# Adapter splits, T sums and one weight combination moved between steps of two in-order engines

**Profile.** One profiled execution on the slowest core, in us unless ns is written; L12 is line 12 of the kernel. 1 busy time (PEld: TensorE's weight loads), 2 busy tenths in 40 slices (PEclk: granted clock), 3 DMA queues, 4 the chain that ended last, 5 costly groups with the idle time before them and its releaser, 6 DMA issues.

```text
span 1242.7 us, 15540 instructions
## 1 busy us (share of the span) xinstructions
PE 1183.0 (95%) x5676; PEld 991.0 (80%) x5676; DVE 926.6 (75%) x1499; ACT 524.5 (42%) x954; POOL 193.0 (16%) x205
## 2 busy tenths in 40 slices
PE   3689999999989999999999999999999999999998
PEld 2578888887878877888888788878887888888886
DVE  7686665764899999838777896577779938777876
ACT  7422222242644455535334463543435525343443
POOL 0143347100000007300000270000005500000000
PEclk9899999999999999999999999999999999999999
DMA  8558877764277579522333785133348731333663
GB/s 287 177 187 271 292 241 240 255 223 140 87 235 246 191 254 346 194 85 77 108 87 101 254 290 184 35 93 89 98 122 311 231 124 51 89 98 96 209 231 133
DMA packets 120111, 219.41 MB, mean 177 GB/s; under 512 B 11234, under 2 KB 61538, under 8 KB 114275
## 3 DMA queue, kind: packets, MB, share of 16 engines
q1 hardware_dynamic: 114658, 210.02, 51.7%
q0 software_dynamic: 5376, 8.40, 2.1%
HBM read 172.08 MB, written 46.30 MB: 176 GB/s over the span
## 4 chain that ended last, share of the span: by engine, by line
PE 75%; DVE 13%; ACT 5%; DMA 4%; issue 2%; SPq 1%; DVEq 0%; ACTq 0%
PE bank_d L1587 18%; PE bank_c L1587 18%; PE bank_a L1587 17%; PE bank_b L1587 10%; PE ps_base L1587 6%; PE ps_conv L1587 3%; DMA xa<-in_x_t 3%; DVE z_r L1028 2%; ACT z_r L731 1%; PE ps_ag L1632 1%; DVE w_r L1028 1%; DVE act L1434 1%; ACT ph_h L738 1%; DVE act_r L1028 1%; DVE x1t L1216 1%
## 5 line engine op out<-in xcount | busy, mean ns | idle before, releaser
L1587 PE MATMUL bank_d<-z_r,w_r 128*128 128x512 f32 x672 | 163.1, 392 | 3.1 <-DVE u L1508 3.1
L1587 PE MATMUL bank_c<-z_r,w_r 128*128 128x512 f32 x672 | 161.9, 390 | 3.3 <-DVE u L1488 3.2
L1587 PE MATMUL bank_a<-z_r,w_r 128*128 128x512 f32 x672 | 161.5, 389 | 0.0
L1587 PEld LDWEIGHTS bank_d<-z_r,w_r 128*128 128x128 f32 x672 | 127.0, 189 | 30.0 <-issue 3.5
L1587 PEld LDWEIGHTS bank_c<-z_r,w_r 128*128 128x128 f32 x672 | 125.8, 188 | 31.2 <-issue 5.3
L689 POOL DMA_INDIRECT low_raw<-in_lora_a,ia_u x96 | 96.7, 1007 | 330.1 <-DVE bg_r L1028 301.8
L1587 PEld LDWEIGHTS bank_a<-z_r,w_r 128*128 128x128 f32 x672 | 125.9, 188 | 26.0
L1028 DVE TENSOR_TENSOR w_r<-w_r 128x512 fp32r<-128x512 f32 x196 | 131.0, 685 | 0.1
L731 ACT ACTIVATE act_r<-act 128x512 fp32r<-128x512 f32 x140 | 88.2, 631 | 83.5 <-PE bank_c L1587 25.5
L1028 DVE TENSOR_TENSOR act_r<-act,act_r 128x512 fp32r<-128x512 f32 x140 | 97.4, 698 | 20.6 <-ACT act_r L731 20.2
L731 ACT ACTIVATE w_r<-w_r 128x512 fp32r<-128x512 f32 x196 | 110.9, 620 | 3.3 <-DMA w_r<-gate_up_scratch 3.3
(11 more groups left out here) (248 smaller groups left out, 1919.1 us busy)
## 6 DMA issues: line engine op xcount, KB each, us to landing
w_r<-gate_up_scratch SPq DMA_DIRECT2D x84, 512.0 KB, 3.8
wdn<-down_split_scratch SPq DMA_DIRECT2D x28, 1024.0 KB, 5.3
wdn<-down_split_scratch SPq DMA_DIRECT2D x28, 768.0 KB, 5.1
toep<-kernel_scratch SPq DMA_DIRECT2D x32, 512.0 KB, 4.4
xa<-in_x_t SPq DMA_DIRECT2D x8, 1024.0 KB, 9.0
x_scratch<-x1t SPq DMA_DIRECT2D x8, 1024.0 KB, 5.9
res<-x_scratch SPq DMA_DIRECT2D x8, 1024.0 KB, 5.7
out_x<-res SPq DMA_DIRECT2D x8, 1024.0 KB, 5.0
```

Of the source, the lines that this page charges most:

```text
L1587: last = pe.matmul(out, wk[a], xk[b], start=start and n == 0, stop=stop and n == total - 1, skip_group_check=more)
```

**Starting point.**

| what | value |
|---|---|
| time, median of 3 runs | 1244.17 us (1242.5 to 1244.18) |
| the profiled execution | 1244.55 us, span 1242.7 us |
| TensorE matmul busy | 1183.0 us, 95% of the span |
| VectorE busy | 926.6 us, 75% |
| ScalarE busy | 524.5 us, 42% |
| granted TensorE clock, whole span | 0.991 |

**Computes.**

```python
result = jnp.einsum('bsd,od->bso', x, base_weight) + base_bias
h = jnp.einsum('bsd,brd->bsr', x, lora_A_w[adapter_ids])
z = result + jnp.einsum('bsr,bor->bso', h, lora_B_w[adapter_ids])

a = z @ (gate_w * (gate_su @ gate_sv)).T
b = z @ (up_w * (up_su @ up_sv)).T
x = x + (silu(a) * b) @ (down_w * (down_su @ down_sv)).T
```

**Modification.** Three things are moved; nothing is added or left out. The T sums in `down`: T1 of pair p is made in step p + 2 (before: step p), and `hidden_sums` of the last pair in step 4 (before: step 0). The adapter splits of the next group are in steps 14, 27, 37 and 42 (before: 13, 21, 29, 37). The first pair of down's weights: VectorE makes C1 and the plain low parts where it did, and the other combinations with their low part after `hidden_sums`, the last thing in pair 0; ScalarE makes their high part in pair 1, ahead of `plain_high(1)`. For the other pairs C3, C2 and C4 come after the plain low parts.

```diff
-AT_STEPS = (13, 21, 29, 37)
+AT_STEPS = (14, 27, 37, 42)
-T4_STEP = 12
+SUMS_STEP, T1_STEP, T4_STEP = 4, 2, 12
@@ ScalarE, pair(g, p)
                     w_high(q + 3)
                     w_high(q + 4)
                     if g == 0:
+                        if p == 1:
+                            combined_high(0)
                         plain_high(p)
                         combined_high(p)
                     w_high(q + 5)
...
                 if g == 0 and p == 0:
                     plain_high(p)
-                    combined_high(p)
@@ VectorE
-            def split_down_pair(p):
+            def split_down_pair(p, plain=True, combined=True):
...
                 wait(dve, dw_out, 80 * p)
                 if p == 0:
                     dve.wait_ge(z_full, 8)
-                dve.tensor_tensor(c1, a21, a22, ALU.add).then_inc(dw_step, 1)
-                dve.tensor_tensor(c3, a11, a21, ALU.subtract)
-                dve.wait_ge(dw_step, 2 * p + 1)
-                dve.tensor_tensor(c2, c1, a11, ALU.subtract).then_inc(dw_step, 1)
-                dve.wait_ge(dw_plain_hi, p + 1)
-                low(dw_row[:, :, 1], raw[:, :, 0:2 * P], dw_row[:, :, 0]).then_inc(dw_split, 1)
-                dve.wait_ge(dw_step, 2 * p + 2)
-                dve.tensor_tensor(c4, a12, c2, ALU.subtract).then_inc(dw_made, 1)
-                low(dw_last[:, 1], a22, dw_last[:, 0]).then_inc(dw_split, 1)
-                dve.wait_ge(dw_hi, p + 1)
-                low(dw_comb[:, :, 1], dw_comb[:, :, 1].bitcast(F32), dw_comb[:, :, 0]).then_inc(dw_split, 1)
+                if plain:
+                    dve.tensor_tensor(c1, a21, a22, ALU.add).then_inc(dw_step, 1)
+                    dve.wait_ge(dw_plain_hi, p + 1)
+                    low(dw_row[:, :, 1], raw[:, :, 0:2 * P], dw_row[:, :, 0]).then_inc(dw_split, 1)
+                    low(dw_last[:, 1], a22, dw_last[:, 0]).then_inc(dw_split, 1)
+                if combined:
+                    dve.tensor_tensor(c3, a11, a21, ALU.subtract)
+                    dve.wait_ge(dw_step, 2 * p + 1)
+                    dve.tensor_tensor(c2, c1, a11, ALU.subtract).then_inc(dw_step, 1)
+                    dve.wait_ge(dw_step, 2 * p + 2)
+                    dve.tensor_tensor(c4, a12, c2, ALU.subtract).then_inc(dw_made, 1)
+                    dve.wait_ge(dw_hi, p + 1)
+                    low(dw_comb[:, :, 1], dw_comb[:, :, 1].bitcast(F32), dw_comb[:, :, 0]).then_inc(dw_split, 1)
@@ VectorE, pair(g, p)
                 if g == 0 and p == 0:
-                    split_down_pair(p)
+                    split_down_pair(p, combined=False)
...
                 if not last:
                     hidden_sums(g, p)
+                if g == 0 and p == 0:
+                    split_down_pair(p, plain=False)
@@ VectorE, down(g)
-                    if i == 0:
+                    if i == SUMS_STEP:
                         hidden_sums(g, PAIRS - 1)
-                    if i < PAIRS:
-                        n = PAIRS * g + i
-                        dve.wait_ge(act_split, STEPS * g + i + 1)
-                        dve.wait_ge(t2_made, n + 1)
-                        dve.tensor_tensor(hidden(g, 0, 0, i), hidden(g, 1, 1, i), t2s[:, i], ALU.subtract
+                    if T1_STEP <= i < T1_STEP + PAIRS:
+                        p = i - T1_STEP
+                        dve.wait_ge(act_split, STEPS * g + p + 1)
+                        dve.wait_ge(t2_made, PAIRS * g + p + 1)
+                        dve.tensor_tensor(hidden(g, 0, 0, p), hidden(g, 1, 1, p), t2s[:, p], ALU.subtract
                                           ).then_inc(t1_made, 1)
```

**After the run.** Run time went up by 0.53%.

The change made the kernel slower: 1251.51 us, median of 6 runs (1248.38 to 1252.87), against 1244.18 us (1242.5 to 1245.6); the ratio is 1.0053, 95% interval 1.004 to 1.0065. The profiled execution was the fastest of the six, 1248.38 us with a span of 1246.5 us. Its first block, which the change does not touch, was short in that execution. So the two traces are compared by stretches that start at the same instruction, and not by their spans.

The account below looks back on a forecast made before the run. The prediction took TensorE, busy for 95% of the span, to set the end. Its terms, +6.0 +1.7 -4.5 = +3 us, gave 1247.2 us, 0.24% slower, with a range of 1242.5 to 1251.

Parts of the forecast that it names:

- The old wait ahead of pair 1's second product: Start of pair 1: without pair 0's combinations ahead of it, 3.0 us of wait and 1.7 us of slow clock go.
- The stores of pair 0 then hold up pair 1: Pair 1's sixth product: new stall of about 9 us, net 6.0 us later, and another 1.7 us at half clock.
- The later order of C3, C2 and C4: Pair 1: these combinations stand behind the plain parts before the sum U3, 0.6 us more.
- The later T sums: Start of each down: 5 to 6 us freed; `hidden_sums` in step 4 gives back about 0.4 us in three downs.
- The adapter splits cost nothing: Adapter splits sit where TensorE has no waits, so their move was put at nothing.
- The strongest opposite case: Pair 0's stores land early, VectorE catches up before the sixth product, only gains stay: about 1239 us; faster by over 0.2%: 0.17.

**Why the prediction was right in direction and too small in size.**

The main cause of the slowdown: the combination of the first pair's down weights was put at the end of its pair, so its stores began late, and the next pair's weights, which use the same tiles, had to wait for them. VectorE stood still for 6.75 us with the sum that TensorE needed queued behind that wait, TensorE was idle for 9.99 us, and pair 1 took 34.22 us in place of 24.07. With the stores of the first pair's weights left out it took 24.74.

The forecast was a loss of 3 us, 1247.2 us; 1251.51 was measured, 0.5 us past the upper end of the range given with it (1242.5 to 1251). Step by step:

- *The old wait ahead of pair 1's second product goes.* Right: 3.15 us became 0.40, and twelve matmuls took 2.98 us in place of 4.58.
- *The stores of pair 0 then hold up pair 1, with a wait of about 9 us before its sixth product and 1.7 us of slow clock.* Right in mechanism, too small: pair 1 lost 10.15 us and not 7.7. Three terms were mis-sized. The stores landed 7.9 us after the first was issued (346.05 to 353.97), where 6.8 had been taken from the kernel before. The lower clock cost 5.31 - 2.88 = 2.4 us, not 1.7. And the combination ended 0.4 us later than put: against a pair 1 that starts at 340.09, the first store was issued at 350.0 and the sixth product began at 366.4, where 349.6 and 364.7 had been forecast.
- *The later order of C3, C2 and C4 was charged 0.6 us in pair 1 and nothing in pairs 2 to 6.* The 0.6 was right: with the old order put back pair 1 took 33.66 us in place of 34.22. The nothing is the step that failed: pairs 2 to 6 took 97.47 us in place of 95.53. In the later pairs, too, the weights stood ahead of the sum that TensorE waits for, and the chain through C2, C4, the high part and the low part had grown: 3.16 us from C1 to the start of the last low part before (369.96 to 373.12 in pair 2), 3.62 after (376.16 to 379.78). TensorE's wait before the sixth product of pair 6 was 0.65 us, where the trace of the kernel before lists none. With the old order put back in pairs 1 to 6 those pairs took 95.48 us.
- *The later T sums free 5 to 6 us in the downs, about 1.2 come back.* The total was right, 4.34 against 4.5, its parts were not, so the agreement is in part luck. Applied alone, the sums and splits shortened the stretch of the downs by 5.1 us, and the kernel to 1238.51 us. In the changed kernel the first down gave back 1.0 us (waits of 0.39 and 0.62 us), the second and third nothing; the forecast had 0.4 in each of three. Why the first down alone is longer there than with the sums alone, 68.5 against 67.5 us from its start to the next group's first matmul, was not isolated; with the first pair's stores left out of the changed kernel it took 67.1.
- *The adapter splits cost nothing.* No wait of TensorE in either trace ends at them; they were not run alone.

Sum by stretches: +10.15 + 1.94 - 4.34 = +7.75 us. The strongest opposite case, that the stores of the first pair would land early beside less traffic, did not come. The DMA engines stood idle from 340 to 346 us in the changed kernel, but beside and behind the stores they moved 350 GB/s (347 to 354 us), against 296 in the kernel before (343 to 350), and the stores landed later.

**What to carry to other kernels.**

Moving work off the place where an engine is late is only free if nothing downstream waits for what the work leaves behind: ask when its tiles come free, which stores must land first, and which instruction stands next in program order behind that wait. Here a wait of 3.15 us was traded for one of 9.99, since the landing of the stores, 7 to 8 us, had been hidden behind other work of VectorE and was now in the open. And a gain that is real can be covered by a loss in the same diff: the T sums and adapter splits alone made the kernel 6.4 us faster, so parts that touch different stretches are best timed apart.

**What the runs showed of the hardware.**

The same five stores landed 6.8 us after the first was issued in the kernel before and with the sums alone (343.14 to 349.91, 341.60 to 348.48), and 7.9 us after it in the three kernels that issue them late (346.05 to 353.97, 348.16 to 356.01, 351.03 to 358.95). The DMA engines were idle before the late stores and moved more while they were under way. By stretch, the kernel before and then the changed one (last two columns: DMA share, GB/s):

```profile
343.00:350.00 7.00, 3.88 (x11) 3.14 (x12) 6.93 (x11) 3.93 (x7) 0.00 (x0) 0.80 0.87 296
```

```profile
340.00:346.00 6.00, 5.13 (x23) 3.92 (x21) 4.77 (x9) 3.11 (x4) 0.00 (x0) 1.00 0.00 0
347.00:354.00 7.00, 5.46 (x24) 4.13 (x22) 0.25 (x2) 0.03 (x1) 0.00 (x0) 1.00 1.00 350
```

What makes the difference of 1.1 us was not isolated. The Trainium skill, "DMA: Bandwidth & Descriptors" (section "Latency and other measured facts"), gives an HBM access 0.2 us on average and 2 us at high load, and calls it the main part of a DMA's fixed cost. No run here shows whether that is the reason.

Waits of 3.11, 3.15 and 3.37 us were enough to bring TensorE's clock down: the twelve matmuls behind them took 4.44, 4.58 and 4.59 us, at a granted clock of 0.64, 0.62 and 0.61. Behind waits of 1.57 and 2.58 us they took 3.02 and 3.01 us, at 1.00. Behind waits of 8.95 to 9.99 us they took 5.22 to 5.46, with 0.52 in the changed kernel, so a longer wait cost some 0.8 us of clock more and not a multiple.

The first product of pair 1, ahead of which these kernels differ in almost nothing, began anywhere from 336.14 to 341.18 us in the six traces. That spread of 5 us is about the gain of the T sums and larger than every effect here but the stall of pair 1, so the smaller effects show only in the stretches.
